# Cross-attention with three feed-forward products: the narrow products of two attention units in one run on TensorE

### What does this kernel compute?

```python
x = x + xattn(layernorm(x), ctx, ctx, mask, W_q, b_q, W_k, b_k, W_v, b_v, W_o, b_o)
x = x + tanh(layernorm(x) @ weight @ aux_weight1 @ aux_weight2 + bias)

# xattn: 16 heads of 32, 1024 queries and 2048 keys per batch element, float32
scores = einsum('bhqd,bhkd->bhqk', q, k) / sqrt(32)
scores = where(mask == 0, -inf, scores)        # mask is 0 for the valid keys of a batch element
out = einsum('bhqk,bhkd->bhqd', softmax(scores), v)
out = out @ W_o.T + b_o
```

### Which lines change?

TensorE's order in the attention is built for two units at a time. After the second half of the scores of an even unit u stand the values products of units u - 2 and u - 1 and, from u = 4 on, the sums of a pair, with nothing between them. `SHARES` says how many of the maxima products stand behind each of the four score steps of two units. The last run holds the values products of units 14 and 15, the sums of the last pair and those of the two last units. VectorE follows the same list; the places at which it takes and divides by the sums are moved to units that fit it.

```diff
--- before.py
+++ after.py
@@ -180,6 +180,7 @@
         AHEAD = 14
         RATE = 3.2
         LATER = 1
+        SHARES = (0.15, 0.3, 0.65, 1.0)
 
         BANK_PASSES = 3 * KC
         V_PASSES = GT * BANK_PASSES
@@ -202,15 +203,14 @@
                     todo.append(between.pop(0))
             todo += between
             waiting = 0
-            for u in range(UNITS):
-                steps = [("scores", u, 0), ("scores", u, 1)]
-                if u:
-                    steps.append(("weigh", u - 1, 0))
-                if u >= 3 and u % 2:
-                    steps.append(("den", (u - 3) // 2, 0))
-                for i, step in enumerate(steps):
-                    todo.append(step)
-                    to = min(AHEAD + int(RATE * (u + (i + 1) / len(steps))), len(maxima))
+            for u in range(0, UNITS, 2):
+                tiled = [("weigh", u - 2, 0), ("weigh", u - 1, 0)] if u else []
+                if u >= 4:
+                    tiled.append(("den", (u - 4) // 2, 0))
+                steps = [[("scores", u, 0)], [("scores", u, 1)] + tiled, [("scores", u + 1, 0)], [("scores", u + 1, 1)]]
+                for share, step in zip(SHARES, steps):
+                    todo += step
+                    to = min(AHEAD + int(RATE * (u + 2 * share)), len(maxima))
                     before = put // PIECES
                     todo += maxima[put:to]
                     put = to
@@ -220,15 +220,15 @@
                         waiting -= 1
                         if waiting == 0:
                             todo.append(("maxT", put // PIECES, 0))
-            todo.append(("weigh", UNITS - 1, 0))
+            todo += [("weigh", UNITS - 2, 0), ("weigh", UNITS - 1, 0), ("den", PAIRS - 1, 0)]
             return todo + [("den_unit", UNITS - 2, 0), ("den_unit", UNITS - 1, 0)]
 
 
-        TAKE, DIVIDE, HIGH_A, LOW_A = (5, 9, 13), (10, 11, 13), (12, 13, 15), (13, 14)
+        TAKE, DIVIDE, HIGH_A, LOW_A = (6, 10, 14), (10, 11, 14), (12, 13, 15), (13, 14)
+        PAIRS = UNITS // 2 - 1
+        DENS = PAIRS + 2
         ORDER = unit_order()
         assert [n for what, n, _ in ORDER if what == "den"] == list(range(UNITS // 2 - 1))
-        PAIRS = UNITS // 2 - 1
-        DENS = PAIRS + 2
 
         def more_order():
```

### What does the profiler show before the change?

The page is one execution under the profiler, slowest core; times in us unless marked ns, Lnnn a source line. Parts: engine busy times, 40 slices in busy tenths (PEclk is TensorE's granted clock), DMA queues, the critical chain, the costliest instruction groups (busy, mean ns, idle before and its releaser), DMA issues.

```text
span 165.7 us, 2059 instructions; the slowest of 8 cores (163.4 to 165.7 us)
## 1 busy us (share of the span) xinstructions
PE 148.6 (90%) x736; PEld 98.2 (59%) x736; DVE 109.7 (66%) x214; ACT 79.1 (48%) x121; POOL 79.7 (48%) x52
## 2 busy tenths in 40 slices
PE   0669886993999999999999999999999989999991
PEld 0537665682888888878864434345433326888890
DVE  0517996143254567777797856758699896699862
ACT  3121478862655322122258968448478962211341
POOL 1002679998660000004993997969849640000081
PEclk9995999999999999999999999999999999999999
DMA  4979998999909996535025000000000002000015
GB/s 129 141 168 365 316 338 210 198 297 163 211 27 232 227 262 210 211 67 191 0 32 229 0 0 0 4 4 0 0 4 2 2 4 67 8 2 0 0 63 190
DMA packets 8976, 18.95 MB, mean 114 GB/s; under 512 B 1394, under 2 KB 2306, under 8 KB 8322
## 3 DMA queue, kind: packets, MB, share of 16 engines
q1 hardware_dynamic: 8642, 17.73, 40.4%
q0 software_dynamic: 320, 1.05, 2.1%
HBM read 11.24 MB, written 1.05 MB: 74 GB/s over the span
## 4 chain that ended last, share of the span: by engine, by line
PE 63%; DMA 15%; POOL 5%; SPq 5%; issue 5%; DVE 3%; ACT 2%; POOLq 0%
PE ps L559 13%; PE ps L410 10%; DMA ctx_sb<-in_ctx,rows_i 10%; PE ps L393 7%; PE ps L395 7%; PE ps L394 7%; PE ps L439 7%; PE ps L429 5%; DMA w_raw<-in_w 5%; PE ps L447 4%; DVE m_run L973 3%; POOL sums L858 3%; SPq L318 3%; POOL ctx_sb L834 2%; SPq L317 2%
## 5 line engine op out<-in xcount | busy, mean ns | idle before, releaser
L973 DVE TENSOR_REDUCE m_run<-ps 128x1 f32<-128x512 f32 x64 | 44.0, 692 | 16.9 <-PE ps L410 16.3
L698 ACT ACTIVATE prob<-ps 128x1024 f32<-128x1024 f32 x32 | 31.3, 1023 | 12.4 <-PE ps L429 12.0
L858 POOL TENSOR_TENSOR sums<-prob 128x2048 f32<-128x2048 f32 x7 | 32.1, 4589 | 10.4 <-ACT prob L698 10.4
L410 PE MATMUL ps<-ks,qs 97*128 97x512 f32 x64 | 26.7, 420 | 0.4 <-DVE m_run L973 0.4
L429 PE MATMUL ps<-qs,ks 99*128 99x512 f32 x64 | 20.3, 411 | 0.0
L410 PEld LDWEIGHTS ps<-ks,qs 97*128 97x128 f32 x64 | 11.9, 187 | 13.7 <-DVE m_run L973 10.1
L841 POOL TENSOR_TENSOR wf_lo<-wf_raw,wf_hi 128x512 fp32r<-128x512 f32 x4 | 5.1, 1291 | 28.4 <-ACT wf_hi L670 28.4
L439 PE MATMUL ps<-prob,vals 128*32 128x512 f32 x128 | 17.0, 604 | 0.0
L899 POOL TENSOR_TENSOR y_out<-y_out,x 128x512 f32<-128x512 f32 x3 | 3.9, 1295 | 23.9 <-ACT y_out L817 23.9
L429 PEld LDWEIGHTS ps<-qs,ks 99*128 99x128 f32 x64 | 11.3, 189 | 6.6 <-ACT prob L698 3.2
L471 PE MATMUL ps<-w_hi 128*128 128x512 f32 x16 | 6.1, 520 | 7.5 <-ACT w_hi L670 7.5
(11 more groups left out here) (135 smaller groups left out, 325.6 us busy)
## 6 DMA issues: line engine op xcount, KB each, us to landing
w_raw<-in_w SPq DMA_DIRECT2D x8, 256.0 KB, 8.0
x_sb<-in_x SPq DMA_DIRECT2D x1, 1024.0 KB, 11.2
wq_raw<-in_wq SPq DMA_DIRECT2D x1, 1024.0 KB, 10.3
wk_raw<-in_wk SPq DMA_DIRECT2D x1, 1024.0 KB
wv_raw<-in_wv SPq DMA_DIRECT2D x1, 1024.0 KB
w_raw<-in_w SPq DMA_DIRECT2D x1, 1024.0 KB, 27.5
qs<-qst_hi SPq DMA_DIRECT2D x4, 256.0 KB, 8.0
ks<-kst_hi SPq DMA_DIRECT2D x4, 256.0 KB, 3.8
```

The costliest lines, as they stand in the source:

```text
L410: M.matmul(ps[:, 4 + turn % 2, :], qs[0:MASK_ROW + 1, h, qt * P:(qt + 1) * P], ks[0:MASK_ROW + 1, h, :], start=True, stop=True).then_inc(n ...
L698: A.activation(prob[:, u % 4, 2 * half:2 * half + 2, :], ps[:, 2 * half:2 * half + 2, :], ACT.Exp, scale=SCALE).then_inc(exp_done, 1)
L858: G.tensor_tensor(sums[:, pair % 2, :, :], prob[:, u % 4, :, :], prob[:, u % 4 + 1, :, :], ALU.add).then_inc(sum_done, 1)
L973: V.tensor_reduce(dst, ps[:, 4 + turn % 2, :], AX, ALU.max).then_inc(nat_done, 1)
```

### How long did it take before?

| what | value |
|---|---|
| time, median of 3 runs (lowest to highest) | 166.78 us (166.33 to 168.35) |
| time of the profiled execution | 167.57 us |
| span of its slowest core | 165.7 us |
| TensorE busy | 148.6 us (90%) |
| VectorE busy | 109.7 us (66%) |
| ScalarE busy | 79.1 us (48%) |
| GpSimd busy | 79.7 us (48%) |
| first product of the output projection starts (L393) | 138.01 us |

### What was expected?

The prediction took TensorE's own order to bound the kernel between 88 and 138 us. Its terms, -3.6 + 2.7 + 3.0 + 1.3 = +3.4 us on 166.8, gave about 170.3 us, range 166.4 to 173.2.

### Did it help?

Change in run time: +5.6%.

| | before | after |
|---|---|---|
| time, median of 4 runs (lowest to highest) | 167.56 us (166.33 to 170.02) | 176.27 us (174.87 to 178.03) |
| ratio, 95% interval | | 1.056 (1.041 to 1.071) |
| span of the slowest core in the profiled execution | 165.7 us | 175.1 us |
| TensorE busy | 148.6 us (90%) | 152.6 us (87%) |
| attention: first score product to first product of the output projection, slowest core | 53.0 us | 60.9 us |

The account below looks back on a forecast made before the run.

Parts of the forecast that it names:

- three waits: Attention: waits made by the new order, for VectorE's maxima (+2.7 us), ahead of unit 12 (+3.0) and in the tail (+1.3).
- its rival: Attention: banks buffer the maxima bursts, tail waits only replace old ones; about 166.5 us, chance of within 2% 0.41.
- the hole: Ahead of the scores of unit 12: the last transpose of maxima stands directly before them, nearly empty time, +3.0 us.
- the saved turns: TensorE in the attention: about 19 separate narrow runs become 8, each saving 0.33 us, -3.6 us in all.
- waits in the tail: Scores of units 13 and 15 stand behind 2.7 us runs, TensorE waits for exponentials; +1.3 us net of old waits.
- waits for VectorE: Between runs, over five pairs of units with maxima: VectorE idles, then TensorE waits for its reductions; +2.7 us.

### Why was the prediction wrong?

The prediction said slower, 170.3 us with a range to 173.2; the kernel took 176.3. The direction was right, and all three waits that it named were there. The sum failed in the sizes of two of them and in one effect that it left out. Its terms add up to 170.2 us, and its rival, in which only the hole stands against the saved turns (3.0 - 3.6), to 166.2 and not 166.5; neither changes the outcome. That rival needed VectorE to catch up beneath the score products, which it did not.

**Main cause.** Merging the narrow products (values and sums) of two units into runs of up to 2.7 us took away the other products that had kept TensorE and its partners busy, and the waits that came of it cost far more than the saved changes between wide and narrow products gave back. The largest net part of the loss is the hole, the idle time of TensorE ahead of the scores of unit 12. The scores of that unit need rows that a transpose on TensorE, two copies on VectorE and two DMAs bring, 3.0 us in all. The old order had other products in between. The new one puts the transpose directly ahead of the scores, and TensorE idles for 2.73 us. Putting that hole alone into the old kernel (with one run less) lengthened the attention from 53.0 to 57.1 us; filling it in the new one, with the transpose moved ahead of a run, shortened it from 61.8 to 58.05. So it is worth 3.7 to 4.1 us of the 8.8 us by which the attention grew on the median core. The rest is waits around the products for the row maxima, net of the saved turns, and waits in the tail, from the scores of unit 11 on. By place, with the kernel in which the hole is filled as the middle step:

| part of the attention | predicted | measured |
|---|---|---|
| first score product to the scores of unit 11: saved turns and waits for maxima | -2.6 + 2.7 = +0.1 us | +3.3 us (36.11 to 39.45) |
| the hole | +3.0 us | +3.7 us (58.05 to 61.8) |
| scores of unit 11 to the output projection: saved turns and waits in the tail | -1.0 + 1.3 = +0.3 us | +1.7 us (16.9 to 18.6) |
| sum | +3.4 us | +8.7 us |

**The saved turns: right in price, one too many in number.** A change from full-width to narrow products and back (a turn) was priced at 0.33 us, and eleven of them at 3.6 us. The old order has 18 separate runs and not 19, so ten turns went, eight of them ahead of the scores of unit 11, and they are worth 3.3 us. In the trace after the change two values runs together take 1.85 us where they took 0.99 each, and the sums behind them 0.86. The Trainium skill, "TensorEngine Tiling (Array Packing)", section Key Properties, says that changing the tiling mode drains TensorE. The trace agrees: the first full-width product behind a run takes 0.43 us instead of 0.23.

**The waits for VectorE: the step that failed most.** Each product for the row maxima is reduced on VectorE out of one of two banks. I estimated 2.7 us of added waits for that, from a steady rhythm of six maxima per pair of units. With 8 saved turns (2.6 us) a growth of 3.3 us means about 6 us of added waiting. Two things were left out. The first pair was crowded: up to the first transpose it took 5.48 us instead of 3.00, of which 0.9 is work moved ahead; with the maxima spread evenly, as in the old order, it was 3.00 again, and the attention 1.3 us shorter. And each transpose of maxima also waits until the last reduction is done, so that its pair had a chain of 3.96 us on VectorE. Halving the columns that each reduction reads (0.42 us instead of 0.69) took 3.1 us from the new order and 0.6 from the old one, up to the last transpose. That shows VectorE's part of the added waits there, about 5.5 us, to be 2.5 us at least. Evenly spread maxima with the hole filled still left the attention at 56.7 us, so their spread alone was not the cause. The trace after the change has VectorE idle for 2.1 to 3.4 us beside each run and the chain on its reductions behind it: a run of 2.7 us empties both banks, VectorE idles, and TensorE pays afterwards.

**The hole: right in time, but the clock was missing.** The idle time, priced at 3.0 us, was 2.73. Behind it the granted clock was 0.53 from 130.5 to 134.0 us, which is mostly its lower level of 1.2 GHz, and all eight cores were at that level for a while. The way from the scores of unit 12 to those of unit 13 took 5.4 to 7.0 us, against 4.2 us with the hole filled and the clock at 1.00: 1.2 to 2.8 us lost to the clock, 2.2 on the median core. The other 1.5 of the 3.7 us lie ahead of the scores of unit 12, where the kernel with the hole filled has waits of its own (0.79 us for VectorE, 0.74 for exponentials). So more than half of the hole's net price was the clock, for which the sum had no term. Before, TensorE was busy without a break of more than half a microsecond between 88 and 138 us, and the clock was 1.00. The Trainium skill, "TensorE: Matmul & The Clock Gate", section What's actually happening, says that "the default state is throttled, and activity releases the throttle". The trace agrees: the clock stayed at 1.00 while TensorE was busy and fell with the long idle time.

**The tail: mis-sized.** I counted 1.3 us of added waits less three saved turns (1.0 us). It was +1.7 us; with the two turns that did go (0.7 us) that is 2.4 us of added waits. The prediction also took the chain as running from matmul to matmul up to 138 us, with all saved turns on it. In the trace of the kernel before, the chain between 121.8 and 134.4 us goes over exponentials and GpSimd's sums instead:

```profile
122.74 1.03 ACT prob L698
...
130.25 4.15 POOL sums L858
...
134.44 1.06 PE ps L447 x8
```

TensorE was busy beside it but for 0.5 us; how much of a turn saved there would have shown in the time, no run tells. Restoring the old order from unit 11 on brought the attention from 58.05 to 56.37 us, which confirms it. ScalarE took 1.95 us for the two exponentials of a unit, and a run of 2.71 us ahead of the next scores is time in which it has none to do.

**What stays open.** The old order in the tail and the evenly spread maxima were not run together. If their gains add up, the attention would take 55.05 us (an estimate), and 2.0 us more than before would be left. Up to the last transpose, 2.5 of the about 5.5 us of added waits are shown to be VectorE's. The other 3.0 are not told apart: with halved reductions the chain there still goes over five reductions and over no exponential, so it does not show that ScalarE makes the remainder.

### What carries over to other kernels?

Where one engine feeds others through small rings of banks, its order is also their schedule: a merge that saves 0.33 us for each turn but keeps the others without work for 2.7 us costs more than it saves. After a reordering, look first for every producer and consumer pair with a round trip over other engines and DMAs, and see that as much work as the trip takes still stands between them. And price a hole on TensorE with the clock that it may take along: here 2.7 us of idle time and the clock cost 3.7 to 4.1 us.

### What did the runs show that I had not expected?

- A single idle time of 2.72 to 2.78 us, after tens of microseconds in which TensorE was mostly busy, came with the lower clock on every core, in all three kernels that had it: the clock fell during it or within 1.8 us behind it. Between the cores the price differed: the attention of the old kernel with the hole took 57.0 us on some and 58.4 us on another.
- Three idle times of 0.64 to 0.79 us within 12 us left the clock at 1.00 in the kernel with the hole filled.
- Without the hole, the length of the attention is the same to about 0.1 us on all eight cores (53.0 to 53.1, 58.0 to 58.1, 56.3 to 56.4, 56.7 to 56.8), while its start is spread over up to 6 us within one execution.
